# A graph attention kernel: column maximum on TensorE and VectorE, edge words stored in an earlier stage, first gathers ahead of the loop, 20 turns for 24

**Profile.** How to read it: one execution, slowest core, us unless ns; L and a number is a source line. 1 busy time by engine, 2 the same in 40 slices (tenths; PEclk the granted TensorE clock), 3 DMA queues, 4 the chain that set the end, 5 groups by cost and what they waited for, 6 DMA issues and landing times. The chain is left out here.

```text
span 1562.2 us, 34737 instructions
## 1 busy us (share of the span) xinstructions
PE 1165.1 (75%) x9468; PEld 681.7 (44%) x9469; DVE 1066.9 (68%) x2758; ACT 428.7 (27%) x796; POOL 654.7 (42%) x757
## 2 busy tenths in 40 slices
PE   1999999999999933229999646666666555488995
PEld 0444444444444421115555135555555444343442
DVE  8856756666676653436664559999999878555754
ACT  2624434444344440003332000000111111063420
POOL 2665652666610000023331058878878876101110
PEclk9999999999999955559999855666666655689998
DMA  9844645546456002136663888888888887312322
GB/s 364 262 136 136 190 136 175 176 135 188 130 173 209 0 27 82 22 131 214 216 210 105 247 256 250 256 266 270 274 270 286 271 261 250 83 42 81 107 107 81
DMA packets 142073, 276.45 MB, mean 177 GB/s; under 512 B 29530, under 2 KB 43167, under 8 KB 142028
## 3 DMA queue, kind: packets, MB, share of 16 engines
q1 hardware_dynamic: 103404, 160.77, 31.1%
q0 software_dynamic: 28720, 98.25, 21.4%
q10 hardware_dynamic: 9904, 16.92, 3.5%
HBM read 230.29 MB, written 45.60 MB: 177 GB/s over the span
## 5 line engine op out<-in xcount | busy, mean ns | idle before, releaser
L387 PE MATMUL sums_ps_agg<-xs,sums_adj 128*128 128x512 f16 x1024 | 387.5, 378 | 39.7 <-DVE xs L462 33.5
L1894 PE MATMUL att_ps_out<-att_rows,att_weights 128*64 128x65 f32 x4608 | 271.2, 298 | 178.3 <-ACT att_ps_out L1824 95.7
L388 PE MATMUL sums_ps_agg<-xs,sums_adj 128*128 128x512 f16 x1024 | 387.7, 379 | 0.0
L1802 POOL DMA_INDIRECT att_rows<-row_d,att_idx x288 | 316.4, 1099 | 87.6 <-issue 73.5
L1894 PEld LDWEIGHTS att_ps_out<-att_rows,att_weights 128*64 128x64 f32 x4608 | 239.2, 205 | 211.0 <-DVE att_weights L1863 140.4
L1854 DVE TENSOR_TENSOR att_higher<-att_t_bc,att_rows 128x512 f32<-128x512 f32 x288 | 197.0, 684 | 0.0
L1863 DVE TENSOR_TENSOR att_weights<-att_higher,att_edges 128x512 f32<-128x512 f32 x288 | 193.4, 681 | 0.0
L387 PEld LDWEIGHTS sums_ps_agg<-xs,sums_adj 128*128 128x128 f16 x1024 | 98.8, 96 | 165.4 <-issue 36.0
L390 PE MATMUL sums_ps_deg<-sums_one,sums_adj 128*128 128x1 f16 x1024 | 169.5, 166 | 0.0
L302 ACT ACTIVATE sums_begun<-sums_slot_row,sums_leads 32x128 f16<-32x128 f32 x320 | 100.3, 388 | 210.8 <-PE sums_ps_row L369 165.5
L390 PEld LDWEIGHTS sums_ps_deg<-sums_one,sums_adj 128*128 128x128 f16 x1024 | 98.2, 96 | 122.9 <-issue 1.7
(11 more groups left out here) (356 smaller groups left out, 1390.6 us busy)
## 6 DMA issues: line engine op xcount, KB each, us to landing
sums_adj_in<-in_adj_t_dram SPq DMA_DIRECT2D x64, 1024.0 KB
att_t_bc<-trow_d ACTq DMA_DIRECT2D x64, 256.0 KB
row_d<-row_all SPq DMA_DIRECT2D x8, 1056.0 KB, 7.0
xs<-in_x_dram SPq DMA_DIRECT2D x8, 1024.0 KB, 12.5
rel_d<-sums_zeros SPq DMA_DIRECT2D x8, 1024.0 KB, 8.0
agg_d<-sums_agg SPq DMA_DIRECT2D x8, 1024.0 KB, 5.2
node_parts<-agg_d SPq DMA_DIRECT2D x32, 256.0 KB
node_parts<-in_x_dram SPq DMA_DIRECT2D x32, 256.0 KB
```

Of the source, the lines that this page charges most:

```text
L387: nc.tensor.matmul(ps_agg[:, i, :], block_t, xs[:, j, 0:F], start=(j == 0), stop=False)
L388: nc.tensor.matmul(ps_agg[:, i, :], block_t, xs[:, j, F:2 * F], start=False, stop=(j == NT - 1))
L1802: gp.indirect_dma_start(rows[:, i, :], None, k.row_d, bass.IndirectOffsetOnAxis(ap=idx[q][:, i - begin:i - begin + 1], axis=0), bounds_che ...
L1894: last = nc.tensor.matmul(ps_out[at:at + DH, (DH + 1) * p:(DH + 1) * (p + 1)], weights[:, i, h, :], rows[:, i, (DH + 1) * h:(DH + 1) * (h ...
```

**Old kernel.**

| | before |
|---|---|
| median of three runs | 1562.16 us (1561.18 to 1565.93) |
| profiled execution, own time | 1564.76 us |
| profiled execution, span | 1562.2 us |
| busy PE / DVE / ACT / POOL | 75% / 68% / 27% / 42% |
| factor stage (first to last work) | 856.6 to about 902 us |
| attention stage | 903.8 to about 1356 us |
| last stage starts | 1363.5 us |

**Computes.**

```python
Wh = einsum('nf,hfd->hnd', x, W)
e_src, e_dst = einsum('hnd,hd->hn', Wh, a1), einsum('hnd,hd->hn', Wh, a2)
e = leaky_relu(e_src[:, :, None] + e_dst[:, None, :], 0.2)
e = where(adj[None] > 0, e, -9e15)
h = elu(einsum('hnm,hmd->hnd', softmax(e, axis=-1), Wh))
...                                  # four dense layers
x = layernorm(x + out)
```

**Change tried.**

- The maximum over lanes is taken by a transpose on TensorE, a reduction on VectorE and a matmul of ones with a diagonal, before TensorE adds up rows; POOL's all-reduce is gone. Two clearing operations move behind the first scaling.
- The edge words are stored into the table by SyncE in the score stage. The blank row is stored behind the first six pieces.
- POOL fetches the first half ring ahead of its loop, which then runs over halves 1 to 4 of a pair of turns.
- The loops run over 20 turns instead of 24.

```diff
-RING, TB, TURNS = 16, 4, 24
+RING, TB, TURNS = 16, 4, 20
...
             sp.dma_start(bqk[:, 1, :], ins["bk"]).then_inc(w_ld, 16)
+            sp.dma_start(tiles_of(k.row_d[0:N, :])[:, :, ROW:ROWD], k.words[:, :, :].bitcast(i32)).then_inc(k.words_st, 16)
...
-            nc.vector.memset(begun[NT:TR, :, :], 1.0).then_inc(ones_ready, 1)
-            nc.vector.memset(no_row[:, :], 0)
+            nc.vector.tensor_reduce(d_own[:, :], sd_all[:, 1, :, :].rearrange("p t h -> p h t"), AX,
+                                    ALU.max).then_inc(own_ready, 1)
             nc.vector.memset(shift_v[:, :], SHIFT_V)
             nc.vector.memset(shift[:, :], SHIFT).then_inc(shift_ready, 1)
-            nc.vector.tensor_reduce(d_own[:, :], sd_all[:, 1, :, :].rearrange("p t h -> p h t"), AX,
-                                    ALU.max).then_inc(own_ready, 1)
+            nc.vector.tensor_copy(heads[:, :].rearrange("h (t g) -> h t g", g=H),
+                                  k.ident[0:H, 0:H].unsqueeze(1).broadcast_to([H, P // H, H]))
+            dve.wait_ge(own_turned, 1)
+            step.then(nc.vector.tensor_reduce(head_max[:, :], ps_small[0:H, 0:P], AX, ALU.max))
+            nc.vector.tensor_scalar(head_diag[:, :], k.ident[0:H, 0:H], head_max[:, 0:1], None,
+                                    ALU.mult).then_inc(head_ready, 1)
             dve.wait_ge(max_ready, 1)
-            nc.vector.tensor_copy(d_all[:, :].rearrange("o (t h) -> o t h", h=H),
-                                  d_max[0:1, :].unsqueeze(1).broadcast_to([1, P // H, H])).then_inc(d_ready, 1)
+            step.then(nc.vector.tensor_copy(d_max[:, :], ps_small[:, P:P + H]))
             nc.vector.tensor_tensor(d_off[:, :, :], sd_all[:, 1, :, :],
                                     d_max[:, :].unsqueeze(1).broadcast_to([P, NT, H]),
                                     ALU.subtract).then_inc(off_ready, 1)
...
-            for c in range(PIECES - 2):
+            scale_rows(0)
+            nc.vector.memset(begun[NT:TR, :, :], 1.0).then_inc(ones_ready, 1)
+            nc.vector.memset(no_row[:, :], 0).then_inc(blank_ready, 1)
+            for c in range(1, PIECES - 2):
                 scale_rows(c)
...
-            sp.wait_ge(shift_ready, 1)
             sp.dma_start(empty[:, :], k.empty_d.rearrange("(p c) o -> p (c o)", p=P)).then_inc(empty_ld, 16)
-            sp.dma_start(k.row_d[N + 1:N + 2, :], no_row[:, :]).then_inc(no_row_st, 16)
-            sp.dma_start(tiles_of(k.row_d[0:N, :])[:, :, ROW:ROWD],
-                         k.words[:, :, :].bitcast(i32)).then_inc(no_row_st, 16)
...
             for c in range(PIECES - 2):
                 store(c)
+            sp.wait_ge(blank_ready, 1)
+            sp.dma_start(k.row_d[N + 1:N + 2, :], no_row[:, :]).then_inc(no_row_st, 16)
             sp.wait_ge(lone_ready, 1)
...
-            gp.wait_ge(own_ready, 1)
-            nc.gpsimd.partition_all_reduce(d_max[:, :], d_own[:, :], P,
-                                           bass.bass_isa.ReduceOp.max).then_inc(max_ready, 1)
...
-            for c in range(3):
-                add_rows(c)
-            pe.wait_ge(d_ready, 1)
-            nc.tensor.matmul(ps_small[:, 0:1], d_all[:, :], k.ones[0:1, 0:1], start=True,
-                             stop=True).then_inc(col_ready, 1)
-            for c in range(3, PIECES):
+            pe.wait_ge(own_ready, 1)
+            nc.tensor.transpose(ps_small[0:H, 0:P], d_own[:, :], k.ident[:, :]).then_inc(own_turned, 1)
+            pe.wait_ge(head_ready, 1)
+            nc.tensor.matmul(ps_small[:, P:P + H], k.ones[0:H, :], head_diag[:, :], start=True, stop=True)
+            nc.tensor.matmul(ps_small[:, P + H:P + H + 1], heads[:, :], head_max[:, :], start=True,
+                             stop=True).then_inc(max_ready, 1)
+            for c in range(PIECES):
                 add_rows(c)
...
+def gathers_in_order(eng, k, gate, fetch):
+
+    total = total_tiles(eng, k)
+    fetch(0, 0, 0)
+
+    def halves(pair):
+        for q in range(1, 5):
+            turn, begin = 2 * pair + q // 2, RING // 2 * (q % 2)
+            with eng.If(total > RING * turn + begin):
+                fetch(turn, begin, q % 4)
+                eng.sem_inc(gate, 1)
+
+    with eng.Fori(0, TURNS // 2) as pair:
+        halves(pair)
+    with eng.If(total > RING * TURNS):
+        with eng.Fori(TURNS // 2, TAB // RING // 2) as pair:
+            halves(pair)
         eng.sem_inc(gate, 1)
...
-            tiles_in_order(gp, k, pool_gate, fetch, 2)
+            gathers_in_order(gp, k, pool_gate, fetch)
```

More of the change, by code:

```diff
@@ L119, in make_kept @@
     k.rows_st = ctx.enter_context(nc.semaphore("rows_st"))
+    k.words_st = ctx.enter_context(nc.semaphore("words_st"))
     k.row_d = dram("row_d", [N + 2, ROWD], i32)
@@ L1474, in attention_factors @@
         d_own, d_max, d_col = sb("d_own", [P, H]), sb("d_max", [P, H]), sb("d_col", [P, 1])
-        d_all = sb("d_all", [1, P])
+        head_max, head_diag, heads = sb("head_max", [H, 1]), sb("head_diag", [H, H]), sb("heads", [H, P])
         d_off = sb("d_off", [P, NT, H])
@@ L1488, in attention_factors @@
         row_ready, ones_ready, begun_ready, chosen = sem("row_ready"), sem("ones_ready"), sem("begun_ready"), sem("chosen")
+        blank_ready = sem("blank_ready")
         hits, counted = sem("hits"), sem("counted")
@@ L1491, in attention_factors @@
         ps_small = ps("ps_small", [P, F])
-        ps_s, s_turned, d_ready = ps("ps_s", [P, F]), sem("s_turned"), sem("d_ready")
+        ps_s, s_turned, own_turned, head_ready = ps("ps_s", [P, F]), sem("s_turned"), sem("own_turned"), sem("head_ready")
         ps_sum = ps("ps_sum", [P, F])
-        own_ready, max_ready, col_ready, z_ready, t_ready = (sem("own_ready"), sem("max_ready"), sem("col_ready"),
+        own_ready, max_ready, z_ready, t_ready = (sem("own_ready"), sem("max_ready"),
                                                              sem("z_ready"), sem("t_ready"))
@@ L1522, in _ @@
                                     ALU.subtract).then_inc(off_ready, 1)
-            dve.wait_ge(col_ready, 1)
-            step.then(nc.vector.tensor_copy(d_col[:, :], ps_small[:, 0:1]))
+            step.then(nc.vector.tensor_copy(d_col[:, :], ps_small[:, P + H:P + H + 1]))
             dve.wait_ge(s_turned, 1)
@@ L1598, in _ @@
                 store(c)
-            sp.wait_ge(no_row_st, 64)
+            sp.wait_ge(no_row_st, 48)
+            sp.wait_ge(k.words_st, 16)
             sp.wait_ge(k.rows_st, 16 * PIECES)
@@ L1687, in _, with total_tiles, tiles_in_order, ring @@
                 long_sections(act, k, ls, act_gate, section)
-def tiles_in_order(eng, k, gate, tiles, apart=1):
-    total = eng.value_load(k.total[0:1, 0:1], min_val=NS, max_val=NS * QMAX)
-    def ring(turn, *which):
+def total_tiles(eng, k):
+    return eng.value_load(k.total[0:1, 0:1], min_val=NS, max_val=NS * QMAX)
+def tiles_in_order(eng, k, gate, tiles):
+    total = total_tiles(eng, k)
+    def ring(turn):
         with eng.If(total > RING * turn):
-            tiles(turn, 0, *which)
+            tiles(turn, 0)
             with eng.If(total > RING * turn + RING // 2):
-                tiles(turn, RING // 2, *which)
+                tiles(turn, RING // 2)
             eng.sem_inc(gate, 1)
[L1701 to L1709, removed]
-    with eng.If(total > RING * TURNS):
-        with eng.Fori(TURNS // apart, TAB // RING // apart) as several:
-            rings(several)
+    with eng.Fori(0, TURNS) as turn:
+        ring(turn)
+    with eng.If(total > RING * TURNS):
+        with eng.Fori(TURNS, TAB // RING) as turn:
+            ring(turn)
+        eng.sem_inc(gate, 1)
+def gathers_in_order(eng, k, gate, fetch):
+    total = total_tiles(eng, k)
+    fetch(0, 0, 0)
[4 more added lines that the diff above has]
+                fetch(turn, begin, q % 4)
+                eng.sem_inc(gate, 1)
+    with eng.Fori(0, TURNS // 2) as pair:
[3 more added lines that the diff above has]
+            halves(pair)
         eng.sem_inc(gate, 1)
@@ L1787, in _, with fetch @@
             nc.gpsimd.tensor_copy(idx[0][:, :], k.index[:, 0:RING // 2]).then_inc(idx_ready, 1)
-            def fetch(turn, begin, u):
+            def fetch(turn, begin, q):
                 half = begin // (RING // 2)
-                q = 2 * u + half
                 gp.wait_ge(arrived, RING * turn + begin + 1)
```

**Forecast.** It took the store queue to end the factor stage and TensorE's empty turns to delay the last stage; 0 + 0.5 (edge words) - 0.5 (gathers) - 4.5 (turns) = -4.5, so 1557.6 us, range 1551 to 1563.

**Effect.** The edit hardly moved the run time (-0.46%).

| | before | after |
|---|---|---|
| median of nine runs each | 1562.16 us (1560.08 to 1568.01) | 1556.68 us (1554.14 to 1559.97) |
| ratio of the runs | | 0.9954, 95% interval 0.9938 to 0.9971 |
| profiled execution, own time | 1564.76 us | 1554.53 us |
| profiled execution, span | 1562.2 us | 1552.2 us |

What follows compares the result with a forecast made beforehand.

Steps and rivals of the forecast that it cites:

- Empty turns: End of attention loop: six empty turns lie before the next stage at 1.1 us each; four fewer give -4.5 us.
- the split of the 8.8 us: TensorE's end at 1354.84 to next stage at 1363.65: 1 us barrier, 1 us leaving the loop, the rest six empty turns.
- Factor stage: TensorE's row sums end near 887 instead of 885.01, but the stage's end near 902 hardly moves: 0, give or take 1.5 us.
- the drain behind them: Factor stage's end: six microseconds of queue under 60 GB/s, then two row stores; starts late before, on a drained queue afterwards.
- Edge words in the score stage: Score stage: the 2 MB of edge words, never on the factor stage's end, may hold up gathers a little: +0.5 us.
- First gathers: Attention loop's start: SyncE's last parameter load releases POOL, so gathers gain only part of 0.8 us: -0.5 us.
- The strongest way to a slower time: POOL's gather loop: new form costs 0.2 us in each of 36 half turns, +7 us, 1565 us; slower had chance 0.07.

Runs made afterwards that it cites:

- run 37: Not a label of a run: the sentence says that POOL had run (executed) 37 index copies, 288 gathers and a clearing in between.

**Why the time was forecast well from a sum that was not.**

The forecast was 1557.6 us and the kernel took 1556.68. The main cause of the measured gain was not in the sum at all. The kernel before takes a maximum over lanes with POOL's all-reduce, and some 560 us later, in the last stage, POOL's first arithmetic instruction starts 7.3 us after its input is there, which holds up VectorE and then TensorE. Without the all-reduce it starts after 0.2 us. This was seen in every profile: 7.3, 7.9 and 7.1 us in the three kernels that have the all-reduce in the factor stage and no earlier arithmetic, where the last stage took 198.7 to 203.0 us, and 0.2 us in the four without it, where it took 191.3 to 194.2. Putting the all-reduce back into the changed kernel brought it to 1563.18 us, ratio 1.0005 to the kernel before for 0.9954; and in the kernel before, one throwaway addition on POOL ahead of need made it 5.8 us faster (ratio 0.9963) with the all-reduce in place. What VectorE loses is less than the delay, since POOL's late instruction took 0.25 us and the prompt one 2.08: POOL's result came 8.65 us after its input for 3.41. TensorE then stood still for 4.88 us, and its next eight products, at a granted clock of 0.50, took 5.30 us for 3.60.

The terms, one by one:

- **Empty turns, forecast -4.5 us (1.1 us each).** The mechanism was right, the size too large. With 20 turns alone the gap between TensorE's last product and the last stage fell by 2.6 us (8.7 to 6.1) and the kernel by 3.6 (ratio 0.9977); between the whole change with 24 and with 20 turns it is 3.6 us of gap. So a turn costs 0.65 to 0.9 us. The failing step was the split of the 8.8 us, in which 2 us were set aside for the barrier and the exit and the rest given to the turns.
- **Factor stage, forecast 0.** That TensorE's row sums would start about 2 us later was right (0.35 to 2.5 us after the stage's begin). What failed is the claim that the drain behind them would give it back. The stage became 1.7 us longer: the sums also lost 0.9 us, in three other kernels with this chain 1.0 to 2.5, because TensorE's granted clock had fallen to 0.50 while it waited for the small steps, and the drain, from the issue of the edge words of the lone row (the one for nodes without an edge) to the next stage, gave back 1.4 us (17.0 to 15.6). Two other kernels with the same factor stage took 49.5 and 51.2 us for it, where this one took 48.8, and three with the stage of before 46.5 to 47.1, so 1.7 us is rather too little. How much of it is the new maximum's is not settled: with only the all-reduce put back the sums started after 0.34 us, and yet the drain took 18.3 us and the stage 48.4.
- **Edge words in the score stage, forecast +0.5 us.** Too small: the next stage began 2.4 us later, and with the store put back the score stage fell from 52.8 to 50.7 us.
- **First gathers, forecast -0.5 us.** That SyncE releases POOL, not POOL's own loop, was right. Index copy and first gather came only 0.07 us closer.
- **The strongest way to a slower time, a dearer gather loop (+7 us).** Nothing of it: the tiles took 435.8 us for 438.7. Whether the new form saved the 3 us is not settled, since kernels with the same loop gave 431.7 to 439.8.

Between the two profiles the last stage gave -7.4 us, the turns -3.7, the start of the attention stage -0.3, the time up to the factor stage +2.7 and the factor stage +1.7, together -7.0; the tiles' -3.0 lie within the scatter of like kernels, and the ratio of the runs says -7.2. The forecast of -4.5 stood at the very edge of the interval (-9.7 to -4.5), and it came that near by luck, by errors that cancel: 7 us of gain missed, and some 5 us of cost missed or gain overrated. The row was there to be read: the first arithmetic of POOL in the last stage, idle for 58.22 us, ended by "issue" and not by the moments. The forecast read only the stages that the change touches.

The Trainium skill, GPSIMD Engine Reference, section "Instruction dispatch", says that the first call to a freshly loaded kernel of POOL pays a load of about 6 us that no instruction of the profile shows. The delays measured here, 7.1 to 7.9 us in the last stage, 10.75 for the throwaway addition and 8.1 to 9.1 at POOL's first arithmetic in the first stage, all without a visible cause, fit that in kind but are longer; no row of this case shows a load, so that the cause is a load of code is not shown here, only that the all-reduce brings the delay and that an early first use hides it.

**What to carry to other kernels.**

When an operation of a special kind leaves or enters an engine, look at that engine's next instruction of the common kind, however far off, and at idle time that ends in "issue": it can be a price of the operation that no row of the operation shows. If it falls on the path, a throwaway instruction in idle time takes it off. And a sum that hits the time proves none of its terms; cut both spans at the same events and compare stretch by stretch before believing it.

**What the runs showed of the hardware.**

- POOL's first arithmetic after an all-reduce began 7.1 to 10.75 us after its input in four kernels, though POOL had run 37 index copies, 288 gathers and a clearing in between and had waited there for tens of microseconds; these did not take the delay upon them. In the first stage of all eight kernels, where it is POOL's first arithmetic of all, it was 8.1 to 9.1 us. The all-reduce of the factor stage itself began 4.0 us after its input in the kernel before (858.68 to 862.64), and 5.5 us in the changed kernel with the all-reduce put back, with POOL's arithmetic of the first layer ahead of it, while the one of the first stage, ahead of all arithmetic, began 0.14 us after (27.83 to 27.97).
- In the changed factor stage TensorE did single small matmuls between waits of 0.35 and 0.62 us, its granted clock fell to 0.50 and stayed there for 3 to 7 us of row sums in four kernels. In the kernel before it waited 1.6 us between two stages and went on with row sums at 1.00.
- A store of 4096 pieces of 512 bytes made SyncE's next issue, of a tiny transfer, take 9.65 us for 0.37 (9.6 to 10.0 us in the four kernels with it).
- A turn of the loop that does nothing but branch past its body cost 0.65 to 0.9 us where TensorE is the engine that all wait for. Over all eight profiles the gap is 8.2 to 8.7 us with 24 turns and 4.9 to 6.1 with 20.
